# Splitting the copy of two rows of shifts between ScalarE and VectorE at two group boundaries of a decoder kernel

**Profile.** One profiled execution on the slowest core, in us unless ns is written; L12 is line 12 of the kernel. 1 busy time (PEld: TensorE's weight loads), 2 busy tenths in 40 slices (PEclk: granted clock), 3 DMA queues, 4 the chain that ended last, 5 costly groups with the idle time before them and its releaser, 6 DMA issues.

```text
span 249.8 us, 3548 instructions; the slowest of 8 cores (245.3 to 249.8 us)
## 1 busy us (share of the span) xinstructions
PE 231.0 (92%) x1383; PEld 140.7 (56%) x1385; DVE 167.6 (67%) x278; ACT 100.8 (40%) x121; POOL 85.8 (34%) x68
## 2 busy tenths in 40 slices
PE   7839999998998999999999997999999899999874
PEld 7616776755665554656554546455546345457753
DVE  1575447694874578865778895879885364896573
ACT  2003401632324863367446339933334456532020
POOL 4510010000001335565553852753550855920100
PEclk9986999986999999999999999999999999999996
DMA  5999980000006200000004000000000000000000
GB/s 121 294 280 269 312 310 13 1 0 3 0 0 240 98 3 0 0 1 0 3 0 157 13 0 3 0 0 0 0 3 0 0 0 3 0 0 0 3 22 21
DMA packets 3792, 13.56 MB, mean 54 GB/s; under 512 B 576, under 2 KB 1088, under 8 KB 3008
## 3 DMA queue, kind: packets, MB, share of 16 engines
q1 hardware_dynamic: 3776, 13.34, 17.7%
HBM read 13.08 MB, written 0.26 MB: 53 GB/s over the span
## 4 chain that ended last, share of the span: by engine, by line
PE 83%; DVE 5%; DMA 4%; issue 3%; ACT 2%; SPq 1%
PE psum L1216 20%; PE psum L1184 12%; PE psum L1205 10%; PE psum L1206 9%; DMA rope_room<-in_cos 4%; PE psum L1161 3%; PE psum L1253 3%; PE psum L1227 2%; PE psum L1130 2%; PE psum L1080 2%; PE psum L1107 2%; PE psum L1018 2%; SPq L339 1%; PE psum L1292 1%; PE psum L1298 1%
## 5 line engine op out<-in xcount | busy, mean ns | idle before, releaser
L730 DVE TENSOR_REDUCE pmax<-psum 128x1 f32<-128x402 f32 x128 | 66.3, 569 | 17.9 <-PE psum L1184 17.6
L528 ACT ACTIVATE fold_room<-psum 128x1024 f32<-128x1024 f32 (+1 forms) x52 | 52.3, 1025 | 60.1 <-PE psum L1206 58.2
L443 POOL TENSOR_TENSOR fold_room<-fold_room 128x1024 f32<-128x1024 f32 (+1 forms) x20 | 49.3, 2463 | 40.7 <-ACT fold_room L528 40.4
L1216 PE MATMUL psum<-fold_room,kv 128*64 128x512 f32 (+1 forms) x208 | 53.1, 609 | 0.8 <-ACT rope_room L460 0.7
L1205 PE MATMUL psum<-QA,K 128*128 128x512 f32 (+1 forms) x104 | 43.1, 415 | 3.2 <-issue 2.1
L1206 PE MATMUL psum<-QM,K 65*128 65x512 f32 (+1 forms) x104 | 41.0, 394 | 0.0
L1184 PE MATMUL psum<-K,QA 128*128 128x402 f32 (+1 forms) x128 | 37.3, 380 | 0.5 <-DVE pmax L730 0.4
L1184 PEld LDWEIGHTS psum<-K,QA 128*128 128x128 f32 (+1 forms) x128 | 22.0, 190 | 22.9 <-issue 13.6
L1205 PEld LDWEIGHTS psum<-QA,K 128*128 128x128 f32 (+1 forms) x104 | 19.2, 185 | 20.1 <-issue 16.6
L754 DVE TENSOR_TENSOR fold_room<-fold_room 128x1024 f32<-128x1024 f32 x15 | 24.8, 1655 | 0.1
L1216 PEld LDWEIGHTS psum<-fold_room,kv 128*64 128x64 f32 (+1 forms) x208 | 12.0, 135 | 19.5 <-issue 15.6
(11 more groups left out here) (159 smaller groups left out, 272.8 us busy)
## 6 DMA issues: line engine op xcount, KB each, us to landing
fold_room<-in_Wq SPq DMA_DIRECT2D x2, 1024.0 KB, 17.7
WoT<-in_Wo SPq DMA_DIRECT2D x1, 2048.0 KB, 26.5
fold_room<-in_kc_q SPq DMA_DIRECT2D x4, 384.0 KB, 13.7
WoT<-in_w_gate SPq DMA_DIRECT2D x1, 1024.0 KB, 5.2
WoT<-in_w_up SPq DMA_DIRECT2D x1, 1024.0 KB, 8.3
WoT<-in_w_down SPq DMA_DIRECT2D x1, 1024.0 KB, 4.8
fold_room<-in_W_qr SPq DMA_DIRECT2D x4, 192.0 KB, 12.0
kckv<-in_kc_kv SPq DMA_DIRECT2D x1, 512.0 KB, 21.0
```

The lines of the kernel that those rows point to most:

```text
L443: pool.tensor_tensor(acc[0:m, :], acc[0:m, :], probs[0:m, slot(t), :], ALU.add).then_inc(add_pool, 1)
L528: act.activation(probs[0:m, slot(t), :].rearrange("p (s n) -> p s n", s=2), psum[0:m, 2 * (t % 2):2 * (t % 2) + 2, :], ACT.Exp).then_inc(p ...
L730: dve.tensor_reduce(pmax[:, s, blk, k:k + 1], bank(*name)[:, 0:CH], AX.X, ALU.max).then_inc(free[BANK[name]], 1)
L1216: ins = pe.matmul(psum[s * DC:(s + 1) * DC, PV, :], kv[0:m, k, 0:DC], probs[0:m, slot(t), s * QC:(s + 1) * QC], start=k == 0, stop=k == NK ...
```

**Starting point.**

| what | value |
|---|---|
| time, median of 3 (lowest to highest) | 252.51 us (252.12 to 255.23) |
| profiled execution: time, span of its slowest core (core 2) | 251.82 us, 249.8 us |
| spans of the 8 cores | 245.3 to 249.8 us |
| span and mean granted TensorE clock of core 2, of core 4 | 249.8 us at 0.963, 245.6 us at 0.993 |
| busy share: TensorE, VectorE, ScalarE, GpSimd | 92%, 67%, 40%, 34% |
| chain of work that ended last: TensorE, VectorE, "issue", ScalarE | 83%, 5%, 3%, 2% |

**Task.**

```python
scores = jnp.einsum('bhsr,bhlr->bhsl', q_r, k_r)
attn = jax.nn.softmax(scores, axis=-1)
ctx_c = jnp.einsum('bhsl,bld->bhsd', attn, kv_rope)
```

**Patch.** ScalarE copied both rows of shifts at every group. Now, for groups 1 and 2 (at the ends of the first two groups), ScalarE copies row 0 and VectorE copies row 1, in a new function that VectorE calls in each pair behind its additions of that pair. TensorE waits for both before the first score tile of the group and before it reuses the PSUM bank. Groups 0 and 3 are as they were.

```diff
             elif user is not None:
                 pe.wait_ge(free[BANK[user]], NTH[user])
+                if user[0] == "nm" and user[1] in (1, 2):
+                    pe.wait_ge(nm_odd, user[1])
...
-                for s in range(2):
-                    ins = evac(QM[g % 2][DC:DC + 1, s, :], bank("nm", g)[64 + 32 * s:65 + 32 * s, :])
+                ins = evac(QM[g % 2][DC:DC + 1, 0, :], bank("nm", g)[64:65, :])
+                if g in (0, NG - 1):
+                    ins = evac(QM[g % 2][DC:DC + 1, 1, :], bank("nm", g)[96:97, :])
                 ins.then_inc(free[BANK["nm", g]], 1)
...
+            def odd_shift(g):
+                wait_full(dve, "nm", g)
+                if g >= 2:
+                    dve.wait_ge(sc_full, NK * (g - 1))
+                dve.tensor_copy(QM[g % 2][DC:DC + 1, 1, :], bank("nm", g)[96:97, :]).then_inc(nm_odd, 1)
...
                 for t in (2 * p - 2, 2 * p - 1):
                     if t >= 0 and t % NK in DVE_ADDS[t // NK]:
                         add(t)
+                for item in SIDE.get(p, ()):
+                    if item[0] == "nm" and item[1] in (1, 2):
+                        odd_shift(item[1])
...
                 if k == 0:
                     freed(pe, "qp", g)
                     freed(pe, "nm", g)
+                    if g in (1, 2):
+                        pe.wait_ge(nm_odd, g)
```

More of the change, by code:

```diff
@@ L297, in decoder @@
         q_high = sem("q_high")
-        nm_done = sem("nm_done")
+        nm_done, nm_odd = sem("nm_done"), sem("nm_odd")
         sc_full, p_ready, pv_done, pv_out = sem("sc_full"), sem("p_ready"), sem("pv_done"), sem("pv_out")
```

**Effect.** The kernel now needs 2.3% more time.

The kernel with the change took 258.94 us (257.72 to 260.03) beside 252.66 us, a ratio of 1.0227 with a 95% interval of 1.0143 to 1.031. Measured again with more runs it took 256.68 us beside 251.89 us, a ratio of 1.0193 (1.0162 to 1.0224). So it is slower, by about 4.8 us in the narrower measurement; whether by more than 2% the two intervals leave open. Both medians of the change are above the forecast of 254.8 us, and the first is outside its range.

The account below looks back on a forecast made before the run. The prediction took TensorE to set the end, busy 92% of the span and holding 83% of the chain. It summed 252.5 + 2.15 - 0.05 = 254.6 us and, for a possible clock fall, predicted 254.8 us, range 253.5 to 257.6.

Parts of the forecast that it names:

- VectorE's order: At the ends of the first two groups, VectorE's copy stands behind its additions; group 2's first tile loses 2.15 us.
- the cost of its copy: VectorE's copy of 512 columns from PSUM takes 0.69 us; one partition should cost as much as 128.
- the additions end 4.5 us after they begin: Ahead of group 2, VectorE's two additions run back to back, slowed beside GpSimd, until 148.29 + 4.50 = 152.79.
- the wait lies whole on the chain: TensorE's wait ahead of group 2 and the matmuls behind it lie on the chain; changes go nearly whole to the end.
- 2.15 us of added wait: Group 2's first tile starts at about 153.55 instead of 151.38; TensorE's wait grows from 1.33 to about 3.5 us.
- the end of the first group: Ahead of group 1, VectorE's copy ends at about 111.5 against ScalarE's 111.57: a gain of 0.05 us or nothing.
- A fall: TensorE's granted clock falls behind group 2's longer wait, costing 1.5 to 3.5 us more; one chance in three, slowest core.
- the sum: Whole kernel: 252.5 us plus 2.15 us lost at group 2 less 0.05 us gained at group 1, 254.6 us.

**Why the prediction was wrong.**

The main cause of the loss is the end of the second group. VectorE's copy of the second row stands behind two of its additions, which end 2.1 us after ScalarE has its row ready (155.75 and 153.61). TensorE waits 3.76 us instead of 1.33 us for the first tile of group 2, and late in that longer wait or behind it its granted clock falls from 1.00 to 0.50 on all 8 cores. With this boundary alone changed the kernel took 256.71 us beside 252.02 us (ratio 1.0177); with the other boundary alone changed it took 251.9 us (ratio 1.0009).

What held:

- That VectorE's order, and not the cost of its copy, decides. The copy took 0.70 us for one partition, where 0.69 us had been taken from a copy of 128 partitions. With the copy put between the two additions, so that only the second, slow one came behind it, the wait was 0.99 us and the time 250.62 us (ratio 0.9933).
- That the additions end 4.5 us after they begin, and that the wait lies whole on the chain: with the clock held up, 2.45 us of the stretch between the transposes of groups 2 and 3 stayed lost. Forecast were 2.15 us of added wait; 2.43 us were measured. The missing 0.28 us are mostly the step from VectorE's copy to the first matmul, 0.26 us (156.74 - 156.48), for which 0.05 us had been allowed.
- That the end of the first group is worth next to nothing: 0.05 us of gain had been forecast, and the wait grew by 0.12 us, for the same step.

The step that failed is the clock. A fall was named, but as one chance in three on the slowest core, with a cost of 1.5 to 3.5 us, so that the likeliest time lay "little above the sum". It was the rule: the clock fell on all 8 cores in each of three traces with this wait (the whole change, its repetition, and the second boundary alone). Its cost was inside the range named, 2.8 us on most cores and some 1.6 us on the two of 24 where it began later: with the same wait filled with matmuls whose output nothing reads, the clock stayed at 1.00 and the stretch between the transposes of groups 2 and 3 fell from 42.06 to 39.28 us, and the kernel took 253.65 us (ratio 1.0044). So the two terms are of like size, 2.4 us of wait and 2.8 us of clock, and the sum had only the first in full.

The trace before had the means to weigh this better. On core 2 it held a wait of 4.28 us that ended at 18.79 us, in and behind which the granted clock was 0.58 and then 0.50, and one of 1.33 us that left it at 1.00. In the place of the first the other cores waited 3.12 to 3.69 us, and on 6 of these 7 the clock fell as well; only on core 3 did it stay at 1.00. Two rows of core 2 and, under them, two of core 3 (a matmul with its wait in brackets, then a window with the granted clock as the third number from the end):

```profile
18.79 1.09 PE L1027 MATMUL psum<-ident,nmW 128*128 128x128 f32 x4 [4.28 <-DVE nmW L662]
19.00:22.00 3.00, 3.00 (x17) 2.67 (x20) 1.81 (x4) 0.49 (x2) 0.00 (x0) 0.50 1.02 302
...
17.42 0.63 PE L1027 MATMUL psum<-ident,nmW 128*128 128x128 f32 x4 [3.42 <-DVE nmW L662]
18.00:20.00 2.00, 2.00 (x19) 1.07 (x17) 1.91 (x4) 0.82 (x2) 0.00 (x0) 1.00 1.01 347
```

A new wait of 3.5 us lies among these, and in these rows the clock fell on 7 of 8 cores, where the prediction gave one chance in three. The length of a wait alone does not decide it: before the change the clock also fell on 6 of 8 cores behind a wait of 1.80 us some 6 us ahead of the end, and between 53 and 56 us on 6 of 8 cores with no wait above 1 us near it. The Trainium skill, "TensorE: Matmul & The Clock Gate", section "What's actually happening", says that the gate follows how busy the array has lately been, with two levels, 1.2 and 2.4 GHz; the trace agrees, with 0.50 behind the wait and 1.00 when it was filled. Its section "HAM oscillation — how this bites in real kernels" describes a wait that makes the next stage start cold; here that stage ran at 0.50 for some 6 us on the slowest core.

A smaller term was not forecast either, with the other sign. From the transposes of group 3 to the end, 6 of 8 cores took 63.6 us before, with the clock at 0.50 for part of the last 10 us; with the change 7 of 8 took 62.6 to 62.8 us without that fall. This gives back 0.8 to 1 us, so that 2.4 + 2.8 + 0.1 - 0.8 = 4.5 us remain beside the 4.8 us measured (256.68 beside 251.89 us). Why the late fall goes wasn't tried and stays open; with the first boundary alone changed it came on 4 of 8 cores. The first measurement, 258.94 us, lies some 2 us higher still; in its one traced execution the slowest core came to the loop 2.4 us later than in the repetition (79.39 and 76.95 us), through stages that the change does not touch.

**What to carry to other kernels.**

Before half of a short task is given to another engine, read where that engine stands in its own order when the task comes up: here VectorE had 2.8 us of additions left when the rows were there (153.02 to 155.78), and the place in the order was worth more than the whole copy. A wait on TensorE that grows can have two prices, the wait and the matmuls that follow at half clock. Look on every core of the trace before at waits of the new length, and count on how many of them the clock fell: here on 7 of 8, which is a term of the sum and not a side chance. Where the wait can't be avoided, matmuls whose output nothing reads can hold the clock: 14 of them took back 2.8 us here.

**What the hardware showed beyond that.**

VectorE's two additions are the same instruction on the same shapes, yet the first took 1.2 us and the second 3.2 us. Both overlap with an addition of GpSimd, but only the second is slowed (timeline of the change, core 3; the second VectorE line is the answer for a window that begins behind the first addition):

```profile
151.24 4.51 DVE L763 TENSOR_TENSOR fold_room<-fold_room 128x1024 f32<-128x1024 f32 x2
...
151.67 3.00 POOL L445 TENSOR_TENSOR fold_room<-fold_room 65x1024 f32<-65x1024 f32 x1 [2.74 <-ACT fold_room L531]
...
152.56 3.19 DVE L763 TENSOR_TENSOR fold_room<-fold_room 128x1024 f32<-128x1024 f32 x1
```

The first of the pair takes 1.22 us, though GpSimd's addition begins 0.8 us before its end; the second takes 3.19 us, with GpSimd at work for 2.1 us of it. With VectorE's copy put between the two additions, and so 0.9 us of GpSimd's work beside the second, that one took 2.01 us. In both cases the second addition ends 1.1 us behind GpSimd's (155.75 and 154.67 us in the change; 152.32 and 151.23 us with the copy between), so nearly the whole of its 1.22 us of work seems to wait for GpSimd's end. VectorE's copy from PSUM beside the same addition of GpSimd took its usual 0.69 us. The Trainium skill, "GPSIMD Engine Reference", section "Key points", says that GpSimd shares its SBUF interfaces with VectorE and that VectorE's instructions with two SBUF inputs contend with it; the trace agrees, with 3.19 us beside 1.22 us. If the second addition took 1.22 us as well, VectorE's copy would start some 2 us sooner; that is an estimate from these rows, as no run here took GpSimd's addition away.
